# Routed feed-forward layers: the shared weights as a product of their own, the experts' weights gathered unsummed

## The edit

The table in SBUF, its sum, its store and the wait for the store are gone; `WsT` alone is loaded early. The gathers read the experts' weights from the input `WrT`, which has the layout that `joint` had. TensorE opens each bank with one product of the shared weights on all 512 tokens (`start=True, stop=False`), and the 16 products of 32 tokens add to it (`start=False`). There are 8 such openings: 2 halves, 2 layers, 2 banks.

```diff
-        table = view(8 * K, [NL, E, HID])
...
-        joint = nc.dram_tensor("joint", (HID, NL, E, HID), F32).ap()
...
             load(WsT[:], "WsT", "table_loaded")
-            load(table, "WrT", "table_loaded")
...
-                        sp.dma_start(wsel[:, hf, :, bass.ds(g, 1), :], joint[:, :, bass.ds(e, 1), :])\
+                        sp.dma_start(wsel[:, hf, :, bass.ds(g, 1), :], t["WrT"][:, :, bass.ds(e, 1), :])\
                           .then_inc(sem(f"routed_loaded{hf}"), 16)
...
-                    sp.wait_ge(sem("table_ready"), NL)
-                    sp.dma_start(joint, table).then_inc(sem("joint_stored"), 16)
                     sp.wait_ge(sem("expsum_ready"), UNITS)
...
-                        sp.wait_ge(sem("joint_stored"), 16)
                         sp.wait_ge(sem("exp_done"), UNITS)
...
-            pool.wait_ge(sem("table_loaded"), 2 * 16)
-            for l in range(NL):
-                pool.tensor_tensor(table[:, l], table[:, l], WsT[:, l, :].unsqueeze(1).broadcast_to([HID, E, HID]),
-                                   ALU.add).then_inc(sem("table_ready"), 1)
             pool.wait_ge(sem("sel_loaded"), 16)
             pool.tensor_copy(sel[:], sel32[:].unsqueeze(2).broadcast_to([96, 32, P])).then_inc(sem("sel_ready"), 1)
...
+            pe.wait_ge(sem("table_loaded"), 16)
             for hf in range(2):
                 pe.wait_ge(sem(f"routed_loaded{hf}"), GROUPS // 2 * 16)
                 for l in range(NL):
...
+                        pe.matmul(ps[:, c, :], WsT[:, l, :], ff[l % 2][:, c * BANK:(c + 1) * BANK],
+                                  start=True, stop=False, skip_group_check=True)
                         for q in range(BANK // GT):
                             g = c * (BANK // GT) + q
                             mm = pe.matmul(ps[:, c, q * GT:(q + 1) * GT], wsel[:, hf, l, g - hf * (GROUPS // 2), :],
-                                           ff[l % 2][:, g * GT:(g + 1) * GT], start=True, stop=True)
+                                           ff[l % 2][:, g * GT:(g + 1) * GT], start=False, stop=True,
+                                           skip_group_check=True)
                         mm.then_inc(sem("ffn_mm"), 1)
...
-            dve.wait_ge(sem("joint_stored"), 16)
             for d in range(2):
                 at = 0 if d == 0 else L - 1
                 dve.memset(decay[d][1][:, :, :, at:at + 1], 0.0).then_inc(sem("late_edges"), 1)
```

## What the kernel has to compute

```python
# 64 groups of 32 tokens; route_id names one of 16 experts for each group
flat = x.reshape(-1, 64)                                  # 2048 tokens
route = jnp.repeat(route_id, n_tok // route_id.shape[0])
h = relu(flat @ Wi.T + bi)                                # 128 wide
for l in range(2):
    shared = (jnp.einsum('nd,shd->snh', h, Ws[l]) + bs[l][:, None, :]).mean(axis=0)   # one shared expert
    routed = jnp.zeros_like(h)
    for e in range(16):
        ye = h @ Wr[l, e].T + br[l, e]
        routed = routed + jnp.where((route == e)[:, None], ye, 0.0)
    h = relu(shared + routed + h)
out = h @ Wo.T + bo
```

## The kernel as it stood

| | value |
|---|---|
| median time | 620.25 us |
| the profiled execution: time, span | 618.55 us, 616.7 us |
| TensorE busy, mean granted clock | 501.3 us (81%), 0.806 |
| VectorE / ScalarE / GpSimd busy | 413.6 / 346.2 / 298.7 us |
| share of the chain that ended last: L970 | 9% |
| `joint` stored | one transfer of 2048 KB, 7.3 us to landing |
| gathers from `joint` | 64 transfers of 128 KB, median 2.8 us to landing |

### Its profile

The page is one execution under the profiler, slowest core; times in us unless marked ns, Lnnn a source line. Parts: engine busy times, 40 slices in busy tenths (PEclk is TensorE's granted clock), DMA queues, the critical chain, the costliest instruction groups (busy, mean ns, idle before and its releaser), DMA issues.

```text
span 616.7 us, 7388 instructions
## 1 busy us (share of the span) xinstructions
PE 501.3 (81%) x2236; PEld 384.7 (62%) x2236; DVE 413.6 (67%) x501; ACT 346.2 (56%) x751; POOL 298.7 (48%) x217
## 2 busy tenths in 40 slices
PE   0999988394698999999997989898874569999920
PEld 0888876141476767767785949898554546656620
DVE  6566777905978998998993531141366758768756
ACT  4367764246799899899711120010333349989821
POOL 7469899800977897879892000001011005545500
PEclk9999999657699999999999555555555569999975
DMA  7922000007222423343233423000000000000001
GB/s 127 287 39 35 2 1 0 0 2 278 87 86 97 161 93 148 102 151 107 85 121 68 103 85 86 1 1 0 1 0 0 2 0 1 2 1 0 0 1 34
DMA packets 27859, 36.87 MB, mean 60 GB/s; under 512 B 7154, under 2 KB 24754, under 8 KB 25138
## 3 DMA queue, kind: packets, MB, share of 16 engines
q1 hardware_dynamic: 27106, 36.06, 19.5%
q10 hardware_dynamic: 720, 0.40, 0.5%
HBM read 33.70 MB, written 2.75 MB: 59 GB/s over the span
## 4 chain that ended last, share of the span: by engine, by line
PE 34%; issue 21%; POOL 17%; ACT 14%; DVE 12%; DMA 1%; ACTq 0%; POOLq 0%; DVEq 0%
PE ps L970 9%; ACT wsel L611 7%; POOL hx L464 7%; PE ps L857 6%; PE ps L768 4%; ACT arena L602 4%; POOL arena L375 3%; PE ps L947 2%; POOL scanbufs L442 2%; PE ps L874 2%; PE ps L779 2%; DVE wsel L1270 2%; POOL wsel L442 1%; PE ps L957 1%; POOL arena L384 1%
## 5 line engine op out<-in xcount | busy, mean ns | idle before, releaser
L602 ACT ACTIVATE arena<-arena,Aneg 128x252 f32<-128x252 f32 x256 | 102.8, 495 | 7.5 <-DVE arena L1225 4.0
L442 POOL TENSOR_TENSOR scanbufs<-scanbufs,arena 128x1024 f32<-128x1024 f32 x32 | 75.7, 2365 | 52.5 <-DVE scanbufs L1270 52.5
L464 POOL TENSOR_TENSOR hx<-arena,hx 128x512 fp32r<-128x512 f32 x32 | 41.3, 1291 | 80.5 <-ACT hx L741 80.5
L442 POOL TENSOR_TENSOR wsel<-wsel,arena 128x1024 f32<-128x1024 f32 x32 | 75.5, 2360 | 4.2 <-DVE wsel L1270 4.2
L1270 DVE TENSOR_TENSOR_SCAN wsel<-arena,ps 128x1024 f32<-128x1024 f32 x32 | 72.5, 2266 | 5.5 <-PE ps L857 3.0
L1270 DVE TENSOR_TENSOR_SCAN scanbufs<-arena,ps 128x1024 f32<-128x1024 f32 x32 | 72.7, 2272 | 4.8 <-issue 2.3
L768 PE MATMUL ps<-blockdiag,features 128*128 128x256 f32 x256 | 62.3, 389 | 15.0 <-DVE blockdiag L1163 15.0
L768 PEld LDWEIGHTS ps<-blockdiag,features 128*128 128x128 f32 x256 | 50.1, 196 | 22.2 <-issue 15.0
L857 PE MATMUL ps<-scanbufs,ident 128*128 128x256 f32 x256 | 59.7, 386 | 0.5 <-POOL scanbufs L442 0.5
L857 PE MATMUL ps<-wsel,ident 128*128 128x256 f32 x256 | 58.9, 383 | 0.0
L1419 DVE TENSOR_TENSOR arena<-arena,ps 128x512 f32<-128x512 f32 x64 | 44.0, 687 | 19.6 <-ACT arena L730 13.7
(11 more groups left out here) (203 smaller groups left out, 839.5 us busy)
## 6 DMA issues: line engine op xcount, KB each, us to landing
arena<-C_rows SPq DMA_DIRECT2D x16, 1024.0 KB, 4.8
wsel<-joint SPq DMA_DIRECT2D x64, 128.0 KB, 2.8
features<-in_xr SPq DMA_DIRECT2D x8, 256.0 KB, 5.2
arena<-in_WrT SPq DMA_DIRECT2D x1, 2048.0 KB, 8.5
joint<-arena SPq DMA_DIRECT2D x1, 2048.0 KB, 7.3
w<-in_w SPq DMA_DIRECT2D x3, 512.0 KB, 5.3
arena<-in_x SPq DMA_DIRECT2D x1, 1024.0 KB, 8.6
out_h<-h SPq DMA_DIRECT2D x2, 256.0 KB, 2.6
```

What stands on the lines that cost most here:

```text
L442: pool.tensor_tensor(x, x, c, ALU.mult).then_inc(sem(f"hC_ready{d}"), 1)
L464: pool.tensor_tensor(hx[:, n % 4, 1], hg[:, n % 4], hx[:, n % 4, 0].bitcast(F32), ALU.subtract)\
L602: ins = act.activation(decay[d][o % 2][:, :, n, lo:lo + L - 1], src[:, :, lo:lo + L - 1], ACT.Exp, scale=Aneg[:, d, e * STATES + n:e * STA ...
```

## Expected

The prediction took TensorE, at a granted clock of 0.50 (1.2 GHz), to bound the feed-forward block. Its terms, 15.2 - 4.8 - 1.5 = +8.9 us, gave 629 us, with a range of 611 to 633 us.

## On the chip

Change in run time: +1.3%.

The changed kernel took 628.10 us (median of 4 runs, 627.52 to 629.07) against 620.39 us for the kernel before (median of 4 runs, 618.81 to 621.81): a ratio of 1.0129, with a 95% interval of 1.0109 to 1.0149. It is slower by 7.7 us. The profiled execution has a span of 625.9 us against 616.7 us, 9.2 us more. The profiled execution of the kernel before was 1.8 us faster than its median, that of the changed kernel 0.4 us, so the two traces lie 1.5 us further apart than the medians do.

The account below looks back on a forecast made before the run.

Parts of the forecast that it names:

- The eight long products: Feed-forward block: 8 added products of 512 columns, 1.9 us each at 1.2 GHz, nothing hiding them, add 15.2 us.
- GpSimd's sum: Ahead of the scan: without the table sum, VectorE's operation before the next transposes ends near 113.2, not 117.96; 4.8 us saved.
- The wait for the store: VectorE's first scan: needs only half the first 2.11 us of fills, so starts near 150.7, not 152.12; 1.5 us saved.
- The clock: Feed-forward block, rival: long products bring 2.4 GHz for about half of 70 us, 612 us (throughout, 594 us); chance one in three.

## Review

### Why the prediction was right in sum, and where one of its terms was not

The main cause: TensorE bounds the feed-forward block, and the change gives it eight more products of 512 columns there at 1.2 GHz. They lengthen the block's products from 60.0 to 73.7 us, 13.7 us, while the work taken away ahead of the scan gives back 4.65 us. With only the long products added (sum, store and wait kept) the kernel took 633.1 us against 620.2 us, 12.9 us more; with only the work ahead of the scan removed, and no long products, it took 614.7 us, 5.5 us less. The whole change measured 628.1 us against 620.4 us; 629 us were forecast.

- **The eight long products, forecast at 15.2 us.** Right in mechanism, 1.5 us too large. The openings take 15.0 us in sum, as forecast from products of the same length (1.9 us each). But the 16 short products behind each take 6.67 us instead of 6.87 us, 1.4 us less over eight banks. Weight loads were busy for 27.4 of 28.0 us before and for 30.1 of 35.0 us after. The saving goes with the opening: where the openings were left out, the 64 short products of each half took 27.5 and 27.3 us again, as before. That the first short product's weights load beside the long opening would explain the 0.2 us a bank, but this is argued from the sums and was not tried. The net is 13.7 us.
- **GpSimd's sum, forecast to give 4.8 us.** Right. Two VectorE operations of 0.43 us each took 3.4 and 4.6 us beside the sum and 2.5 and 0.43 us beside the shorter cast that came forward; counted from ScalarE's logarithm, the transposes begin 5.1 us earlier. With the table's load and the sum put back (no store) the kernel took 633.6 us against 628.1 us, and the DMA engines stood idle while VectorE was held. When in the changed kernel GpSimd's cast was moved behind the scan too, it took 625.8 us, and both operations took 0.43 us. So these operations, with both inputs in SBUF, are held until GpSimd's instruction ends. VectorE's scans, which read one input from PSUM, are not: they took 2.26 us beside GpSimd's additions and 2.29 us ahead of the first of them. The Trainium skill, in "SBUF — State Buffer", section "SBUF: two separate sides", calls the port pair that the two engines share "an exclusive lock, not a bandwidth split", held for the whole instruction; among the VectorE operations that take it are those with two SBUF inputs, against a GpSimd instruction that reads SBUF. By that rule, the trace agrees: VectorE's operation ended at 117.96 us, 0.3 us behind the end of GpSimd's second addition at 117.68 us.
- **The wait for the store, forecast to give 1.5 us.** This step failed: it gave 0.4 us in the traces and nothing that the times of whole runs show. The prediction took half of the first 2.11 us of fills to be enough for the first scan. The scan does need only half of those 16 records, one fill of two. But the two fills lie on different strips of 32 rows, run side by side and end together, and one fill alone takes just as long, 2.08 us. The fills ended at 151.74 us and the wait at 152.12 us, so at most 0.4 us was to be had. With the long products kept, the kernel with the sum but without the store took 633.6 us, that with both 633.1 us. The profile put VectorE's 4.6 us of idle time down to the transfer, since that was the last of two waits by 0.4 us.
- **What was not in the sum.** The transposes began 5.4 us earlier than before, but the softplus of the scan's second quarter only 4.6 us earlier. Three products of the x projection took 4.65 us instead of 4.03 us, and the first state additions 4.46 us instead of 3.96 us, as in the changed kernel's trace more of each ran before the clock rose from 1.2 to 2.4 GHz; the 0.4 us of the store's wait was gained in between. In the traces of all seven kernels here the same three products took 3.99 to 5.11 us, and 3.99, 4.90 and 5.11 us in three variants without the sum and the store. So these 1.1 us are not shown to come from the change: one trace of each kernel does not fix the stretch ahead of the block to better than about 1 us.
- **The clock, which the prediction named as the strongest way to the other side: if the long products brought it to 2.4 GHz for half of the block, 612 us, or 594 us throughout.** It did not happen in the kernel as changed: the granted clock was 0.50 over both halves. Each opening of 1.9 us stands between 6.7 us of short products. With the same products in another order, the first layer's four openings back to back, the clock rose and the kernel took 622.8 us, 5.3 us less. It fell again after some 5 us of short products, so they do not keep it. The rival was a real mechanism, but this order does not set it off. "TensorE: Matmul & The Clock Gate" in the Trainium skill, section "What's actually happening", has it that "the default state is throttled, and activity releases the throttle"; the trace of the four openings agrees. But the stretch that stayed at 1.2 GHz reads as 35.0 of 35.0 us busy, so the busy share of the profile alone does not tell which level is granted.

Two misses with opposite effects on the total (1.5 us too much for the products, over 1 us too much for the store) cancelled, which is luck: 15.2 - 4.8 - 1.5 was forecast, 13.7 - 4.65 was found. That is why a sum of +8.9 us came out at +9.0 us in the trace; by the medians it is +7.7 us, as the profiled execution of the kernel before was one of its fastest. With the mechanism right in its two large terms, the sign and most of the size were not luck.

### What to carry to other kernels

Folding a shared matrix into the gathered ones ahead of time pays where the block that uses them is bound by TensorE and the fold runs elsewhere: price the extra product at the clock of that very stretch, and look what the fold holds up. A wait named in an idle row is worth only the time until the next thing that the engine also needs; follow that one to its end, and count records on separate row strips as running together, not one after another. If long products must be added to a stretch of short ones at 1.2 GHz, try them back to back, and read the granted clock of the windows, not TensorE's busy share.

### What the runs showed of the hardware that was not expected

- Two groups of products (eight records each, on 32-row strips of their own) took 2.10 us together, and one group alone 2.08 us, both at 1.2 GHz.
- VectorE operations of 0.43 us took 2.5 to 4.6 us beside a single GpSimd instruction of 3.6 to 4.7 us on SBUF, and each ended some 0.3 us behind it. The profile shows this as a longer VectorE instruction, not as idle time before it. Even a VectorE cast of 16x64 elements took 3.46 us beside GpSimd's cast, and 0.18 us once it came after it. Moving that GpSimd cast by some 210 us, behind the scan, was worth 2.3 us of the whole.
- The order of the same products changed the clock: 0.50 throughout with openings of 1.9 us apart, and 0.98 over 7 us with four of them together.
